# Graph convolutions as products of edge counts and rows: rows in two float32r parts instead of three bfloat16 parts, counts in bytes, and more target buckets done as products

## Chip, cores and metric

The kernel runs on one core of one Trainium2 chip. The metric is the device time of one execution in microseconds (us). Three runs of the kernel before gave a median of 4019.49 us (4014.2 to 4021.83).

## What is computed

`x` is 6250 nodes of 256 features, and 100,000 edges (`src`, `dst`, sorted by `dst`) join them. Four residual layers follow each other; the third of them, three graph convolutions, is the place of the change.

```python
edge_index = jnp.stack([src, dst])
x = x + _L0_gnn_ref(_layernorm(x), src, dst, edge_weight, ...)        # one weighted sum over edges
x = x + _L0_ffn_ref(_layernorm(x)[None], ...)[0]                      # mixture of 8 experts, the best 2
x = x + _L1_gnn_ref(_layernorm(x), W, b, gamma, beta, edge_index)     # three convolutions
x = x + _L1_ffn_ref(_layernorm(x)[None], ...)[0]                      # slice attention

# _L1_gnn_ref: self loops added, norm = dinv[row] * dinv[col]
for i in range(3):
    h = x @ W[i]
    h = jax.ops.segment_sum(h[row] * norm[:, None], col, num_segments=n) + b[i]
    x = jax.nn.relu(layernorm(h) * gamma[i] + beta[i])
```

## The kernel before

**Stages.** The 6250 nodes are 49 tiles of 128. In order of time: a prologue and the first layer's sum over edges, which POOL drives with 782 indirect gathers of 128 rows each (L908); routing; the experts (`experts`), bound to TensorE (PE); `combine`, which adds the expert outputs, normalises and makes the first convolution's rows `h * dinv` into `ACC` (SBUF) and `table` (DRAM); `layers_hybrid`, the three convolutions, called passes 1, 2 and 3; then attention and the projection. The last pass also computes the slice weights (softmax) of the attention for each finished group of node tiles.

**A pass.** The sum over edges is made in two ways side by side. The first `F` tiles of targets, called buckets, are made as dense products: a matrix `A` in DRAM (`kept_A`) holds, for each bucket, how often each source node points to each target. It is filled in earlier stages by POOL with indirect scatters (`edges`, L1796), one for each of the first `TD` tiles of 128 edges, 360 in all: `EARLY` of them while routing, most between the experts' blocks, the last `LATE` = 42 in `combine`, six ahead of each of seven copies. SP loads `A` in pieces of 7 source tiles (L2677), and PE multiplies each piece's 128x128 counts with the rows of its source tile (`dense`, L2775 and L2777). A bucket takes 49 such products, `F` is 23, 23 and 21 in the three passes: 67 x 49 = 3283 products. All other edges are gathered by POOL in tiles of 128 rows (L2736), and PE adds them up with one-hot matrices in groups of 8 tiles (`lanes`, L2795; `spread`, L2805); POOL may be `RG` = 24 tiles ahead of PE. There are 782 edge tiles in all, so a pass gathers 782 minus `TD`: 422, 422 and 454, together 1298.

**The rows in exact parts.** The counts are small whole numbers and exact in bfloat16; a float32 row is held as the sum of three bfloat16 rows. The first two lie side by side in the memory of `X` (`both`, 512 columns), the third in `third_h` (256 columns). So each product is two matmuls with the same weights: 128x512 and 128x256. ScalarE (ACT) and VectorE (DVE) make the parts, by 21 lots of two or three tiles in each pass (`rests`, `second_parts`, `third_parts`). DVE adds each finished bucket to `ACC` with two additions (`dense_sum`, L3021 and L3023).

**What sets the order.** No scheduler: every engine runs its own loop over steps `s`, one for each gathered tile. `Pass.quota(s)` says how many products PE has issued by step `s`, spread evenly up to step `END`; `Pass.GROUPS` gives each pair of node tiles a step `at`, and the normalisation, ReLU, transposes, the next product with `W` and the store into the next table come at fixed distances behind it (`nodes`, `turns`, `products`, `scaled_rows`, `store`). A pass's first gather waits until all stores of the pass before have landed.

Of the kernel before, what the change touches and what calls it, by code (L numbers as in the profile page):

```python
# [14 lines left out]
BF16 = mybir.dt.bfloat16  # L15
I32 = mybir.dt.int32
# [59 lines left out]
RG = 24  # L76
MAXDEG = 64
# [67 lines left out]
WIDE, NARROW = Pass(23, 754, 3, 10, AHEAD_MM, 0), Pass(21, 734, 7, 14, AHEAD_MM, 0)  # L145
PASSES = {1: Pass(23, 754, 3, 10, 0, 9), 2: WIDE, 3: NARROW}
# [18 lines left out]
def build(nc, ins, out, dram):  # L165
    with ExitStack() as top:
# [9 lines left out]
        c = dict(ident=sb("ident", [P, P]), eps=sb("eps", [P, 1]), valid=sb("valid", [P, NT]), ACC=sb("ACC", [P, NT + 1, AW]),  # L176
                 mvx=sb("mvx", [P, NT, 2]), rsx=sb("rsx", [P, NT]))
        with ExitStack() as g:
            c.update(
                lane=sb("lane", [P, P], F32, g), X=sb("X", [P, NT, D], F32, g),  # L180
                ones_row=sb("ones_row", [P, NT], F32, g),
                step_src=sb("step_src", [P, STEPS + R], I32, g), step_dst=sb("step_dst", [P, STEPS + AHEAD], F32, g),
# [7 lines left out]
                     s_moved=[sem(f"a_moved{k}") for k in range(NG)])  # L190
            moe = dict(
# [6 lines left out]
            d = dict(place=sb("place_d", [P, TD], I32, g), one=sb("one_d", [P, TD], BF16, g), s_ed=sem("d_ed"), s_ix=sem("d_ix"),  # L198
# [10 lines left out]
def prologue(nc, ins, dram, c, sb, pb, sem):  # L209


    with ExitStack() as ctx:
# [29 lines left out]
        bad = sb("bad", [P, 8], F32, ctx)  # L242
# [125 lines left out]
        def _(v):  # L368
# [23 lines left out]
            def strand(t):  # L392
# [39 lines left out]
                elif t == 6:  # L432
# [3 lines left out]
                    v.tensor_scalar(bad[:, 5:6], head[:, TD // G:TD // G + 1], float(F * P), None, ALU.is_ge)  # L436
                    v.tensor_scalar(bad[:, 7:8], head[:, TM // G:TM // G + 1], float(FN * P), None, ALU.is_ge)
# [585 lines left out]
def first_steps(nc, ins, dram, c, moe, d, sb, pb, sem):  # L1023
# [3 lines left out]
    with ExitStack() as ctx:  # L1027
# [9 lines left out]
            dsd=sb("dsd_r", [P, NT], F32, ctx), zero=sb("zero_r", [P, PC, P], BF16, ctx), bank=[pb(f"bank_r{k}", ctx) for k in range(8)],  # L1037
# [1032 lines left out]
def two_parts(c):  # L2070

    return c["X"][:, :, :].rearrange("p t d -> p (t d)").bitcast(BF16).rearrange("p (t d) -> p t d", d=2 * D)


def convolutions(nc, ins, out, dram, c, moe, d, sb, pb, sem):
    with ExitStack() as ctx:
        w = sb("w_g", [P, LAYERS, KD, D], F32, ctx)
        vec = sb("vec_g", [P, 3, LAYERS, D], F32, ctx)  # L2080
        b = dict(
            w=w, vec=vec, stat=sb("stat_g", [P, TG, 6], F32, ctx),
# [22 lines left out]
        d = dict(s_piece=c["s_moved"][0:AB], s_rest=sem("h_rest"), s_second=sem("h_second"), s_third=sem("h_third"),  # L2105
# [3 lines left out]
        with nc.If(apart > 0):  # L2109
            with ExitStack() as own:  # L2110
                b.update(z=sb("z_p", [P, TG, D], F32, own), xin=sb("xin_p", [P, TG, D], F32, own),
                         xt=sb("xt_p", [P, TG, D], F32, own))
                ring_tiles(c["ring"], "p", sb, own)
                layers_apart(nc, dram, c, b, q)
            slices_apart(nc, ins, dram, c, e, bank, sb)
        with nc.Else():
            with ExitStack() as own:
                b.update(z=sb("z_h", [P, 2, D], F32, own), xin=sb("xin_h", [P, 2, D], F32, own),
                         xt=sb("xt_h", [P, 2, D], F32, own))
                d.update(rows=sb("rows_h", [P, RG, D], F32, own), hot=sb("hot_h", [P, 2 * GB, LOW], F32, own), mid=sb("mid_h", [P, 2, D], F32, own),  # L2120
                         spread=place, first=two_parts(c)[:, :, 0:D], second=two_parts(c)[:, :, D:2 * D], both=two_parts(c),
                         third=sb("third_h", [P, NT, D], BF16, own),
                         rest=[c[name][:, 0:3 * D].rearrange("p (t d) -> p t d", d=D) for name in ("step_dst", "step_w")],
                         piece=sb("piece_h", [P, AB, PC, P], BF16, own), bank=bank)
# [6 lines left out]
                         red=sb("red_h", [P, 2, 3, HEADS], F32, own), sdx=sb("sdx_h", [P, 2], F32, own))  # L2131
                layers_hybrid(nc, ins, dram, c, b, d, e, q)
        with ExitStack() as own:
            e.update(mo=sb("mo", [P, PAIRS, D], F32, own), far=sb("far", [P, BEYOND, HEADS_W], F32, own))
# [112 lines left out]
def combine(nc, ins, dram, c, moe, d, b, e, q, bank, sb, sem):  # L2247

    w, vec, xin, xt, pT, pM = b["w"], b["vec"], b["xin"], b["xt"], b["pT"], b["pM"]
    with ExitStack() as ctx:  # L2250
        mv, sd = sb("mv_c", [P, 2, TG, 2], F32, ctx), sb("sd_c", [P, 2, TG], F32, ctx)
        rs, nb = sb("rs_c", [P, 2, TG], F32, ctx), sb("nb_c", [P, 2, TG], F32, ctx)
        got = sb("got_c", [P, GOT, 2, TG, D], F32, ctx)
# [41 lines left out]
        def _(g):  # L2295

            for k in range(NG):
# [4 lines left out]
                g.tensor_copy(two_parts(c)[:, k * TG:(k + 1) * TG, 0:D], c["ACC"][:, k * TG:(k + 1) * TG, 0:D]).then_inc(c["s_hd"], 1)  # L2302
# [66 lines left out]
        def _(v):  # L2369
            def added(g):  # L2370
                v.wait_ge(s_got[g % GOT], 32 * (g // GOT + 1))
                for k in range(2):
                    for u in range(TG):
# [3 lines left out]
                        v.scalar_tensor_tensor(out=c["X"][:, t, :], in0=got[:, g % GOT, k, u, :], scalar=moe["wt"][:, k, t:t + 1],  # L2377
# [213 lines left out]
def layers_hybrid(nc, ins, dram, c, b, d, e, q):  # L2591
# [56 lines left out]

    def parted():
# [3 lines left out]
        for l in range(1, LAYERS):  # L2653
            p, steps = PASSES[l], []
            for j, g in enumerate(ORDER):
                at = min(s for s in range(p.TD, ET) if p.quota(s) >= p.MM - (PT - 1 - j) * PC) + 2
                ready = max(p.GROUPS[p.group_of(t)][2] for t in range(g * PC, g * PC + PC)) + 13
# [5 lines left out]
    NP = len(PARTS)  # L2663

    def part(o):

        g, a, z = PARTS[o % NP]
        return slice(g * PC + a, g * PC + z), d["rest"][o % 2][:, 0:z - a, :]

    with nc.Block() as block:  # L2670
        @block.sync
        def _(sp):
            def piece(n):
                i, k = piece_of(n) // PT, ORDER[n % PT]
# [918 lines left out]
```

## Time and profile before

| | us |
|---|---|
| median of 3 runs | 4019.49 |
| profiled execution, own time | 4022.68 |
| its span | 4020.7 |
| passes 1 to 3, first gather to the end of the last softmax | 2056.8 to 3930 |
| PE busy, whole span | 3335.8 (83%) |
| POOL busy, whole span | 2640.3 (66%) |
| mean granted TensorE clock | 0.914 |

Busy times are those of the profiled execution. A matmul's end is modelled and matmuls overlap, so the mean of one row is longer than what one adds to a train of them; the busy time of a group in a view by stretches is a union and counts overlaps once. Idle time of an engine that nothing waits for costs nothing.

### The profile page before, as it was taken

What the parts mean: (1) busy time and instruction counts of PE and PEld (TensorE: products, weight loads), DVE (VectorE), ACT (ScalarE), POOL (GpSimd) and SP (SyncE); (2) the same over time, 40 slices, a digit from 0 to 9 for tenths busy, and PEclk for the clock granted to TensorE, in tenths of its full rate; (3) what the DMA queues carried; (4) which work ended last, traced back from release to release, by engine and by line L of the source; (5) the groups of instructions that cost most, each with busy time, mean ns of one, the idle gap of its engine ahead of it and who ended that gap; (6) DMA issues with size and microseconds to landing.
All of it is one profiled execution on the core that took longest, in us unless ns stands there. A gap on an engine that the chain in (4) does not pass through costs nothing. (4 is left out here: it accounts for less than half of the span.)

```text
span 4020.7 us, 53015 instructions
## 1 busy us (share of the span) xinstructions
PE 3335.8 (83%) x18159; PEld 2365.7 (59%) x18159; DVE 1910.3 (48%) x5605; ACT 1022.1 (25%) x2263; POOL 2640.3 (66%) x2692
## 2 busy tenths in 40 slices
PE   1666676766679999999659999889999699999869
PEld 1445454545458888888535566455555355665547
DVE  5577775554561111111563333624333556767763
ACT  1333333333302222222431111311111312323320
POOL 5777777777536666666477777667777577766600
PEclk6788877888889999999879999999999799999979
DMA  6544444444236666666646666556666365555533
GB/s 183 154 153 155 140 157 156 143 156 144 77 102 198 200 198 200 215 206 208 245 130 187 194 189 195 154 154 184 190 186 193 111 189 179 177 173 175 162 133 109
DMA packets 373994, 679.12 MB, mean 169 GB/s; under 512 B 79775, under 2 KB 268742, under 8 KB 372950
## 3 DMA queue, kind: packets, MB, share of 16 engines
q1 hardware_dynamic: 242726, 361.58, 27.3%
q0 software_dynamic: 121440, 300.42, 25.5%
q10 hardware_dynamic: 9552, 13.63, 1.0%
q8 instruction: 151, 2.47, 0.2%
q14 instruction: 125, 1.02, 0.1%
HBM read 566.78 MB, written 108.61 MB: 168 GB/s over the span
## 5 line engine op out<-in xcount | busy, mean ns | idle before, releaser
L2736 POOL DMA_INDIRECT rows_h<-table,step_src x1298 | 1278.4, 985 | 501.0 <-issue 391.8
L2775 PE MATMUL bank_g<-X,piece_h 128*128 128x512 bf16 x3283 | 1087.8, 380 | 0.0
L908 POOL DMA_INDIRECT rows_r<-table,step_src x782 | 752.7, 963 | 241.9 <-issue 216.3
L2777 PE MATMUL bank_g<-third_h,piece_h 128*128 128x256 bf16 x3283 | 896.1, 273 | 0.0
L933 PE MATMUL bank_r<-rows_r,hots_r 128*128 128x257 f32 x1564 | 519.5, 485 | 342.0 <-ACT rows_r L918 341.4
L933 PEld LDWEIGHTS bank_r<-rows_r,hots_r 128*128 128x128 f32 x1564 | 353.9, 239 | 482.8 <-ACT rows_r L918 402.6
L2775 PEld LDWEIGHTS bank_g<-X,piece_h 128*128 128x128 bf16 x3283 | 321.9, 98 | 366.6 <-issue 13.1
L918 ACT ACTIVATE rows_r<-rows_r,step_w 128x256 f32<-128x256 f32 x782 | 342.0, 498 | 612.2 <-DMA rows_r<-table,step_src 612.2
L1796 POOL DMA_INDIRECT kept_A<-one_d,place_d x360 | 356.3, 990 | 113.4 <-issue 108.5
L944 DVE TENSOR_SCALAR hots_r<-lane,step_dst 128x128 f32<-128x128 f32 x782 | 225.9, 306 | 372.7 <-PE bank_r L933 362.0
L1912 PE MATMUL pH_e<-xe_e,w_e 128*128 128x256 f32 (+1 forms) x1824 | 374.6, 364 | 2.3 <-DMA b_e<-in_L_ffn_b 2.3
L1923 PE MATMUL pY_e<-w_e,h_e 128*128 128x256 f32 x1680 | 373.7, 380 | 0.0
L2777 PEld LDWEIGHTS bank_g<-third_h,piece_h 128*128 128x128 bf16 x3283 | 321.9, 98 | 75.2 <-issue 14.4
L1912 PEld LDWEIGHTS pH_e<-xe_e,w_e 128*128 128x128 f32 x1824 | 326.5, 191 | 43.2 <-issue 2.7
L1923 PEld LDWEIGHTS pY_e<-w_e,h_e 128*128 128x128 f32 x1680 | 315.9, 191 | 40.9
L1889 ACT ACTIVATE h_e<-pH_e,prm_e 128x256 f32<-128x256 f32 (+1 forms) x456 | 183.8, 454 | 583.8 <-PE pH_e L1912 583.8
L2795 PE MATMUL bank_g<-rows_h,hot_h 128*32 128x256 f32 x2596 | 179.6, 393 | 74.0 <-issue 49.3
L1867 DVE TENSOR_SCALAR xe_e<-pT_e,prm_e 128x256 f32<-128x256 f32 (+1 forms) x114 | 54.3, 518 | 347.9 <-PE pT_e L1900 347.9
L1942 POOL DMA_INDIRECT y<-y_e,moe_put x105 | 104.8, 998 | 167.8 <-DVE y_e L1879 150.7
L3021 DVE TENSOR_TENSOR ACC<-bank_g,ACC 128x256 f32<-128x256 f32 x67 | 28.4, 425 | 380.9 <-PE bank_g L2777 380.7
L1879 DVE TENSOR_TENSOR y_e<-pY_e,b_e 128x256 f32<-128x256 f32 x105 | 40.1, 420 | 313.2 <-PE pY_e L1923 313.2
L977 DVE SCALAR_TENSOR_TENSOR ACC<-bank_r,mask,ACC 128x257 f32 x392 | 170.5, 476 | 14.8 <-issue 8.9
(392 smaller groups left out, 3989.4 us busy)
## 6 DMA issues: line engine op xcount, KB each, us to landing
w_e<-in_L_ffn_W SPq DMA_DIRECT2D x114, 1024.0 KB
piece_h<-kept_A SPq DMA_DIRECT2D x469, 224.0 KB
kept_A<-zero_r SPq DMA_DIRECT2D x161, 224.0 KB
rows_h<-table,step_src POOLq DMA_INDIRECT x1298
got_c<-y SPq DMA_DIRECT2D x14, 896.0 KB, 9.8
kept_sw<-vec_g SPq DMA_DIRECT2D x49, 256.0 KB
rows_r<-table,step_src POOLq DMA_INDIRECT x782, 2.8
table<-ACC SPq DMA_DIRECT2D x48, 256.0 KB, 3.3
```

The source lines that it names most:

```text
L908: nc.gpsimd.indirect_dma_start(out=r["rows"][:, x, 0:D], out_offset=None, in_=r["table"][:, :], in_offset=bass.IndirectOffsetOnAxis(ap=c[" ...
L918: act.activation(r["rows"][:, x, 0:D], r["rows"][:, x, 0:D], ACT.Copy, scale=c["step_w"][:, k:k + 1]).then_inc(r["s_scaled"], 1)
L933: pe.matmul(psum[k // G % len(psum)][:, 0:AW], r["hots"][:, k % HOTS, :], r["rows"][:, k % R, 0:AW], start=(k % G == 0), stop=(k % G == G ...
L944: v.tensor_scalar(r["hots"][:, k % HOTS, :], c["lane"][:, :], c["step_dst"][:, k:k + 1], None, ALU.is_equal).then_inc(r["s_hot"], 1)
L1796: nc.gpsimd.indirect_dma_start(out=dram["A"][:, :], out_offset=bass.IndirectOffsetOnAxis(ap=d["place"][:, col:col + 1], axis=0), in_=d["on ...
L1889: a = act.activation(h[:, k, 0:w], pH[j][:, n * BR:n * BR + w], ACT.Gelu, bias=prm[:, b % 2, 2 * KD + k:2 * KD + k + 1])
L1912: mm = pe.matmul(pH[j][:, n * BR:n * BR + halves * P], w1[:, q, k, o:o + P], xe[:, b % 2, k, 0:halves * P], start=(k == 0), stop=(k == KD ...
L1923: mm = pe.matmul(pY[m][:, 0:D], h[:, j, m * P:(m + 1) * P], w2[:, q, j, :], start=(j == 0), stop=(j == HJ - 1))
L2736: nc.gpsimd.indirect_dma_start(out=d["rows"][:, x, :], out_offset=None, in_=tables[l - 1][:, :], in_offset=bass.IndirectOffsetOnAxis(ap=c[ ...
L2775: pe.matmul(pD[o % 2][:, :], d["piece"][:, n % AB, x % PC, :], d["both"][:, t, :], start=(x == 0), stop=False)
L2777: mm = pe.matmul(pD[o % 2][:, 0:D], d["piece"][:, n % AB, x % PC, :], d["third"][:, t, :], start=False, stop=(x == NT - 1))
L2795: mm = pe.matmul(sums_bank(l, m)[k:k + LOW, 0:D], d["hot"][:, i % (2 * GB), :], d["rows"][:, i % RG, :], start=(i % GP == 0), stop=(i % GP ...
```

## The change

The row parts become two, both float32r (a 4-byte type whose value is rounded on writing), side by side in one access: one matmul of 128x512 for each product instead of two. `A` holds bytes; ACT turns each loaded piece of 7 x 128 bytes a partition into float32r weights (`conversions`, three buffers `counts`). The two halves of a bucket's sum are added by one reduction. The parts take more memory, so finished bucket rows no longer keep a slot of `ACC` each: four slots are used in turns (`slot`, `TURN`), the rows go to the table and are read back (`rows_back`), a bucket's own rows enter by a product with the identity (`own`), and in pass 3 the results go to `x2` and come back at the end (`final`, `finals_back`). Buckets: 27, 27 and 23 (`TD` 424, 424, 360), so 77 x 49 = 3773 products, 71 of the buckets with one more for the own rows; gathers 358, 358 and 422, together 1138; scatters 424, of them 56 in `combine` (8 ahead of each copy) and 44 while routing. POOL may be 16 tiles ahead instead of 24. The chunks of 7 source tiles are taken in natural order. The count of equal edges looks 48 neighbours ahead in steps of 4 instead of 64 in steps of 8.

```diff
-RG = 24
-MAXDEG = 64
+RG = 16
+MAXDEG = 48
-AB = 4
-ORDER = (0, 1, 4, 5, 2, 3, 6)
+AB, CV = 4, 3
+ORDER = (0, 1, 2, 3, 4, 5, 6)
-EARLY = (10, 33)
-LATE = 42
+EARLY = (16, 44)
+LATE = 56
-SEEN, SHIFTS, COUNTING = 64, 8, (4, 12, 19, 25)
+SEEN, SHIFTS, COUNTING = 48, 4, (4, 12, 19, 25)
-WIDE, NARROW = Pass(23, 754, 3, 10, AHEAD_MM, 0), Pass(21, 734, 7, 14, AHEAD_MM, 0)
-PASSES = {1: Pass(23, 754, 3, 10, 0, 9), 2: WIDE, 3: NARROW}
+WIDE, NARROW = Pass(27, 754, 3, 10, AHEAD_MM, 0), Pass(23, 734, 5, 14, AHEAD_MM, 0)
+PASSES = {1: Pass(27, 754, 3, 10, 0, 9), 2: WIDE, 3: NARROW}
+LT, TURN = 19, 4
+RINGED = {1: FN + 1, 2: FN + 1, 3: FN}
+def slot(l, t):
+    return LT + t % TURN if t < RINGED[l] else t
...
@@ TensorE, dense
                     if m % PC == 0:
-                        pe.wait_ge(d["s_piece"][n % AB], MOVED + 16 * (n // AB + 1))
+                        pe.wait_ge(d["s_conv"], n + 1)
                     t = ORDER[x // PC] * PC + x % PC
-                    pe.matmul(pD[o % 2][:, :], d["piece"][:, n % AB, x % PC, :], d["both"][:, t, :],
-                              start=(x == 0), stop=False)
-                    mm = pe.matmul(pD[o % 2][:, 0:D], d["piece"][:, n % AB, x % PC, :], d["third"][:, t, :],
-                                   start=False, stop=(x == NT - 1))
+                    sums = pD[o % 2][:, :].rearrange("p (k d) -> p k d", k=2)
+                    if x == 0 and i < RINGED[l]:
+                        pe.matmul(sums, d["own"][:, :], both.both(i), start=True, stop=False)
+                    mm = pe.matmul(sums, d["counts"][:, n % CV, x % PC, :], both.both(t),
+                                   start=(x == 0 and i >= RINGED[l]), stop=(x == NT - 1))
@@ ScalarE
+            def conversions(last):
+                for n in range(turned_pieces[0], last):
+                    act.wait_ge(d["s_piece"][n % AB], MOVED + 16 * (n // AB + 1))
+                    if n >= CV:
+                        act.wait_ge(d["s_used"], n - CV + 1)
+                    act.activation(d["counts"][:, n % CV, :, :], d["piece"][n % AB][:, :, :], ACT.Copy).then_inc(d["s_conv"], 1)
+                turned_pieces[0] = max(last, turned_pieces[0])
...
-                        if l == 1 and s == p.TD + k + 1:
-                            second_parts(k)
-                        if s == SPLIT[l][k] + 2:
-                            second_parts(l * NP + k)
-                        if s == SPLIT[l][k]:
+                        if s == FIRSTS[l][k]:
                             first_parts(l, k)
+                    conversions(converted(l, min(s, ET)))
@@ VectorE, dense_sum
+                    v.tensor_reduce(c["ACC"][:, slot(l, i), 0:D], pD[o % 2][:, :].rearrange("p (k d) -> p d k", k=2), AX.X, ALU.add).then_inc(d["s_sum"], 2)
@@ SyncE
+            def finals_back():
+                sp.wait_ge(d["s_final"], FINAL + 16 * len(FINALS))
+                sp.wait_ge(e["s_un"], NARROW.FIRST[FINALS[-1] + 1])
+                sp.dma_start(c["ACC"][:, 0:FN, 0:D], dram["x2"].rearrange("(p t) d -> p t d", p=P)[:, 0:FN, :]).then_inc(d["s_back"], 16)
...
             attend_loads(sp, ins, e)
+            finals_back()
```

How the instructions move is shown at three places. On PE, where pass 2 ends and pass 3's first products are issued (`bank_g` are the accumulators, `rows_hl` the two parts, `counts_h` the turned pieces); before:

```order
L2805 MATMUL bank_g<-mid_h,place_d 128x256
L2749 MATMUL bank_g<-ident,xin_h 128x128 x4
L2759 MATMUL bank_g<-w_g,xt_h 128x256 x4
L2814 MATMUL bank_g<-w_g 128x256 x4
L2775 MATMUL bank_g<-X,piece_h 128x512
L2777 MATMUL bank_g<-third_h,piece_h 128x256
```

and now, where pass 1 ends and pass 2 begins:

```order
L2871 MATMUL bank_g<-w_g,xt_h 128x256 x4
L2889 MATMUL bank_g<-rows_hl,own_h 128x512
L2890 MATMUL bank_g<-rows_hl,counts_h 128x512 x40
L2908 MATMUL bank_g<-rows_h,hot_h 32x256 x8
L2890 MATMUL bank_g<-rows_hl,counts_h 128x512 x9
```

The pair of matmuls of each product has become one, and a bucket begins with the one for its own rows.

On ACT, in the middle of pass 2, the work on the node groups; before:

```order
L2896 ACTIVATE sd_g<-mv_g,eps 128x2
L2902 ACTIVATE xin_h<-z_h 128x256 x2
L2908 ACTIVATE xt_h<-bank_g 128x256 x2
L2914 ACTIVATE ACC<-bank_g,dinv 128x256 x2
L2896 ACTIVATE sd_g<-mv_g,eps 128x2
```

and now:

```order
L3016 ACTIVATE xin_h<-z_h 128x256 x2
L3022 ACTIVATE xt_h<-bank_g 128x256 x2
L3048 ACTIVATE counts_h<-piece_h_27496 128x896
L3048 ACTIVATE counts_h<-piece_h_27497 128x896
L3030 ACTIVATE ACC<-bank_g,dinv 128x256 x2
L3048 ACTIVATE counts_h<-piece_h_27498 128x896
L3010 ACTIVATE sd_g<-mv_g,eps 128x2
```

The turning of pieces stands between the steps of the groups, in one queue with them.

On POOL, at the end of `combine` (the scatters into `A` and the copy of 7 tiles of rows into their first part); before:

```order
L1796 DMA kept_A<-one_d,place_d 25165824x1 x6
L2302 CAST X<-ACC 128x7x256
```

and now:

```order
L1814 DMA kept_A<-one_d,place_d 29360128x1 x8
L2349 CAST rows_hl<-ACC 128x1792
```

Each of the seven copies has eight scatters ahead of it instead of six.

## Rows read from the trace of the kernel before

**Rows 1.** Stretches: us, busy PE, PEld, DVE, ACT, POOL (x count), clock, DMA, GB/s

```profile
1163.00:1945.00 782.00, 756.50 (x3724) 667.47 (x3724) 107.84 (x292) 185.05 (x457) 483.08 (x495) 0.99 0.60 199
2056.80:2598.00 541.20, 503.08 (x3434) 300.79 (x3434) 236.91 (x612) 88.05 (x205) 412.90 (x422) 0.97 0.62 184
2598.00:2631.50 33.50, 19.43 (x81) 11.57 (x82) 21.08 (x50) 13.06 (x28) 0.06 (x1) 0.75 0.07 24
2631.50:3171.20 539.70, 502.08 (x3442) 300.74 (x3440) 222.99 (x605) 83.08 (x201) 411.37 (x422) 0.99 0.62 183
3171.20:3196.40 25.20, 13.04 (x40) 8.33 (x40) 7.77 (x20) 5.93 (x14) 0.01 (x1) 0.64 0.08 27
3196.40:3465.30 268.90, 258.79 (x1639) 152.75 (x1640) 156.07 (x406) 60.14 (x81) 205.84 (x207) 0.98 0.60 181
3465.30:3830.90 365.60, 351.75 (x2186) 211.60 (x2183) 254.36 (x657) 118.81 (x155) 248.25 (x247) 0.99 0.55 167
3830.90:3930.00 99.10, 59.06 (x244) 42.50 (x245) 62.11 (x160) 20.07 (x30) 0.00 (x0) 0.76 0.32 125
```

**Rows 2.** POOL in order of time, in pass 2: start, us, instruction, idle before

```profile
2899.22 0.95 POOL L2736 DMA_INDIRECT rows_h<-table,step_src  x1 [0.30 <-issue]
2900.47 0.94 POOL L2736 DMA_INDIRECT rows_h<-table,step_src  x1 [0.30 <-issue]
```

**Rows 3.** What ended POOL's idle time before its gathers L2736: us, times

```profile
  PE bank_g L2795: 50.6, 27
```

**Rows 4.** Waits: engine, tile and line, who for: us in total, times, longest

```profile
DVE place_d L3002 <- PE bank_g L2795: 242.0, 81, 18.7
...
ACT w_g L2960 <- DVE w_g L3171: 216.9, 49, 9.7
```

**Rows 5.** Products alone (tile piece_h), pass 2 and end of pass 3: PE, PEld

```profile
2631.50:3171.20 539.70, 378.37 (x2238) 218.70 (x2236) 0.99 0.62 183
3465.30:3830.90 365.60, 191.34 (x1090) 106.37 (x1087) 0.99 0.55 167
```

**Rows 6.** Costliest groups, L3549: busy us, mean ns, idle before

```profile
L3549 PE MATMUL bank_g<-mo,X 128*128 128x256 f32 x256 | 55.7, 379 | 1.8 <-PEq L3392 1.8
```

**Rows 7.** Loads and matmuls by line: duration min/median/max ns, first and last start

```profile
L2775 PEld LDWEIGHTS bank_g<-X,piece_h x3283: 96/98/152, 2084.9 to 3793.7; 128*128 128x128 bf16 x194
...
L3549 PEld LDWEIGHTS bank_g<-mo,X x256: 186/190/190, 3928.3 to 4010.9; 128*128 128x128 f32 x128
```

**Rows 8.** ACT L2920, today's first parts: min/median/max ns and forms

```profile
L2920 ACT ACTIVATE X<-ACC x42: 612/624/843, 2563.9 to 3196.6; 128x512 bf16<-128x512 f32 x28, 128x768 bf16<-128x768 f32 x14
```

**Rows 9.** DVE by line: a reduction (min/median/max ns); a half bucket added (busy, mean, idle)

```profile
L3174 DVE TENSOR_REDUCE red_h<-w_g x49: 651/667/686, 3274.7 to 3885.2; 128x8 f32<-128x512 f32 x49
...
L3021 DVE TENSOR_TENSOR ACC<-bank_g,ACC 128x256 f32<-128x256 f32 x67 | 28.4, 425 | 380.9 <-PE bank_g L2777 380.7
```

**Rows 10.** POOL in order of time: routing (two waits), and between two experts' blocks

```profile
1120.49 0.24 POOL L1732 IOTA token<- 128x98 f32 x1 [9.83 <-ACTq L1714]
...
1167.93 0.98 POOL L1934 DMA_INDIRECT tok_e<-tokens,moe_inv  x1 [16.48 <-POOLq L1714]
...
1510.26 1.01 POOL L1942 DMA_INDIRECT y<-y_e,moe_put  x1 [3.01 <-DVE y_e L1879]
```

**Rows 11.** PE's idle time before L1900, the experts' first matmul of a block

```profile
  DMA tok_e<-tokens,moe_inv: 35.9, 10
```

**Rows 12.** POOL in order of time, end of combine and start of pass 1

```profile
2031.41 1.68 POOL L2302 CAST X<-ACC 128x1792 bf16<-128x1792 f32 x1 [5.11 <-ACT ACC L2350]
2033.25 0.98 POOL L1796 DMA_INDIRECT kept_A<-one_d,place_d  x1 [0.16 <-issue]
2034.54 0.96 POOL L1796 DMA_INDIRECT kept_A<-one_d,place_d  x1 [0.30 <-issue]
...
2049.70 1.68 POOL L2302 CAST X<-ACC 128x1792 bf16<-128x1792 f32 x1
2056.83 0.99 POOL L2736 DMA_INDIRECT rows_h<-table,step_src  x1 [5.44 <-issue]
```

More of the change, by code:

```diff
@@ L15 @@
 BF16 = mybir.dt.bfloat16
+F32R = mybir.dt.float32r
+U8 = mybir.dt.uint8
 I32 = mybir.dt.int32
@@ L2119, in convolutions @@
                          xt=sb("xt_h", [P, 2, D], F32, own))
[L2120 to L2124, printed above, removed]
+                d.update(rows=sb("rows_h", [P, RG, D], F32, own), hot=sb("hot_h", [P, 2 * GB, LOW], F32, own),
+                         mid=c["step_off"][:, 256:256 + 2 * D].bitcast(F32).rearrange("p (k d) -> p k d", k=2), spread=place,
+                         piece=[nc.alloc_sbuf_tensor_at(f"piece_h{k}", [P, PC, P], U8, offset=at) for k, at in enumerate(
+                             [c["moe_at"] + k * PC * P for k in range(AB - 1)] + [c["src_at"]])],
+                         own=nc.alloc_sbuf_tensor_at("own_h", [P, P], F32R, offset=c["place_at"] + 8 * P),
+                         counts=sb("counts_h", [P, CV, PC, P], F32R, own), bank=bank)
+                d.update(parts=c["parts"])
                 spare = w[:, :, :, :].rearrange("p l k d -> p (l k d)")
@@ L2663, in layers_hybrid, with part, back, nth_back @@
     NP = len(PARTS)
-    def part(o):
-        g, a, z = PARTS[o % NP]
-        return slice(g * PC + a, g * PC + z), d["rest"][o % 2][:, 0:z - a, :]
+    both = d["parts"]
+    def part(k):
+        g, a, z = PARTS[k]
+        return g * PC + a, g * PC + z
+    BACK = [k for k in range(NP) if part(k)[0] < RELOADED]
+    assert all(part(k)[1] <= RELOADED for k in BACK)
+    FIRSTS = {l: [max(x + (3 if n in BACK else 0) - n for n, x in enumerate(SPLIT[l][:k + 1])) + k for k in range(NP)] for l in SPLIT}
+    LOADED = 2 * len(BACK) + 1
+    RAW = [(d["s_raw"], 0), (d["s_final"], MOVED), (d["s_back"], 3 * 16)]
+    def back(n):
+        s, base = RAW[n % 3]
+        return s, base + 16 * (n // 3 + 1)
+    def nth_back(l, k):
+        return (l - 1) * len(BACK) + BACK.index(k)
+    FINAL, BACKED = (RAW[x][1] + 16 * len(range(x, LOADED, 3)) for x in (1, 2))
+    def part_of(t):
+        return next(k for k in range(NP) if part(k)[0] <= t < part(k)[1])
+    def stored(l, t):
+        return TAB + 16 * (TILES * (l - 1) + PASSES[l].group_of(t) + 1)
+    FINALS = [k for k, (t, _, _) in enumerate(LAST_OF) if t < FN]
+    def converted(l, s):
+        return min(used(l, s - 1) + CV, PIECED)
     with nc.Block() as block:
@@ L2912, in scaled_rows @@
                 act.wait_ge(q["M"], l * NT + PASSES[l].FIRST[k] + n + 1)
+                if t >= TURN and t < RINGED[l]:
+                    act.wait_ge(q["tab"], stored(l, t + n - 1 - TURN))
                 for u in range(n):
[L2914 removed]
+                    act.activation(c["ACC"][:, slot(l, t + u), 0:D], pM[u], ACT.Copy, scale=dinv(t + u)).then_inc(q["h"], 1)
             def first_parts(l, k):
[L2917 to L2925 removed]
+                a, z = part(k)
+                if k in BACK:
+                    act.wait_ge(*back(nth_back(l, k)))
+                    rows = both.place(a, z)
+                else:
+                    act.wait_ge(d["s_used"], earlier(l + 1)[2] - PT + 1 + k // 3)
+                    act.wait_ge(q["h"], l * NT + max(PASSES[l].FIRST[PASSES[l].group_of(x) + 1] for x in range(a, z)))
+                    rows = c["ACC"][:, a:z, 0:D]
+                act.activation(both.firsts(a, z), rows, ACT.Copy).then_inc(d["s_first"], 1)
+            def conversions(last):
[5 more added lines that the diff above has]
+                turned_pieces[0] = max(last, turned_pieces[0])
+            turned_pieces = [0]
+            act.activation(d["own"][:, :], c["ident"][:, :], ACT.Copy).then_inc(d["s_first"], 1)
             for l in range(1, LAYERS):
@@ new lines, in second_parts @@
+            def second_parts(l, k):
+                a, z = part(k)
+                if l == 0:
+                    v.wait_ge(c["s_hd"], PARTS[k][0] + 1)
+                else:
+                    v.wait_ge(d["s_first"], 1 + (l - 1) * NP + k + 1)
+                rows = both.place(a, z) if l > 0 and k in BACK else c["ACC"][:, a:z, 0:D]
+                v.tensor_tensor(both.seconds(a, z), rows, both.firsts(a, z).bitcast(F32), ALU.subtract).then_inc(d["s_third"], 1)
+                rested[0] = l * NP + k + 1
```

167 lines of the change are left out of this document (104 added, 63 removed).

## The prediction

> **What bounds the kernel now.** I read the stretches first, cut where a pass's gathers begin and end, then POOL's gathers, then PE's products in the same stretches, then what ACT and DVE wait for.
>
> The stretches [rows 1] say which engine sets each stage. In the experts PE is busy 756.5 of 782.0 us. In passes 1 and 2 PE is busy 503.1 of 541.2 and 502.1 of 539.7, so both PE and POOL look full, and the gathers decide: in order of time one starts 1.25 us behind the other with nothing but 0.30 of issue between them [rows 2], and 422 in 539.7 us are 1.279 each. So a pass costs its gathers, and then a turn-over of 33.5 or 25.2 us with POOL idle. Pass 3 has two parts: 207 gathers in 268.9 us, 1.299 each, and 247 in 365.6, 1.480 each, with PE busy 351.8 of 365.6. There PE is the bound; all that POOL waits for PE's release of row slots is 50.6 us, 27 times [rows 3]. DVE and ACT are not: DVE waits 242.0 us for gathered groups and ACT 216.9 us for the softmax's subtraction [rows 4].
>
> The products are most of PE's load: 378.4 us for 2238 matmuls in pass 2 and 191.3 us for 1090 in the end of pass 3 [rows 5], so 338 to 351 ns for a pair of 768 columns.
>
> **Gathers.** 64 fewer in passes 1 and 2 each. At 1.25 that is 80.0 us, at the pass's own mean 81.9; I take 81 for each, **-162**, if PE keeps up and the turn-overs stay.
>
> **Products.** 1323 in each of these passes instead of 1127, and 24 for own rows. No row shows a float32r matmul. From below, a column as in bfloat16: 338 ns x 512/768 = 225 ns. From above, a column as in float32: the 256 columns of one float32 matmul add 55.7 us / 256 = 218 ns to a train [rows 6], so 436 ns for 512. I take 225: that the rows have to be split in two exact parts says that this type holds fewer bits than float32, as bfloat16 does, and what makes a float32 column dear is then not asked for; bfloat16 is the nearer row. The upper end is a rival below.
>
> With 225, pass 2 asks PE for 1347 x 0.225 = 303 us and at most the other 502.1 - 378.4 = 124: 427 us beside 459 of gathers. PE is fuller than that where the products are spread (up to step 754), but no fuller than now: a step has 3.89 products of 225 ns, 0.87 us, where it had 2.76 pairs of 338, 0.93. So POOL keeps the pace. What the shorter ring (16 rows' tiles for 24) costs is nothing as long as PE stays within 8 tiles, 10 us.
>
> A product's weights are float32r too, and these load more slowly: 190 ns against 98 as medians [rows 7]. They are covered: the train of 218 ns a matmul has such a load in every matmul [rows 6, 7]. The Trainium skill, TensorE: Matmul & The Clock Gate, section Weight-path perf modes — Fast Weight Load (FWL) and DoubleRow, says that the fast load is only on for types other than FP32; the 98 against 190 agrees. By it the load would weigh against the change; the train of 218 ns says that it is hidden, and the rival that it is not stands below.
>
> **Pass 3.** 32 fewer gathers, 422, and 1127 products with 23 own ones for 1029 pairs. In the first 207 steps PE has less to do than now (2.91 x 0.225 = 0.65 us of products a step for 2.44 x 0.35 = 0.85), so 268.9 us stay. By then 40 + 207 x 2.906 = 641 products are out; 486 and some 10 own ones remain, 112 us at 225 ns where 191.3 stood. PE's other work there, 351.8 - 191.3 = 160.4 us, stays (the softmax of the groups), with the 13.9 us of idle time: 286 us for 215 gathers, 1.33 each. Bounds: 1.25 (POOL alone, 269 us) and 1.480 (nothing gained, 318 us). Pass 3 is then 268.9 + 286 = 555 for 634.5: **-79.5**, between -97 and -48.
>
> **ACT.** 539 pieces of 896 elements are turned. First parts took 612 ns for 512 and 843 for 768 [rows 8], so 843 + 128 x 231/256 = 958 ns, 181 us in pass 2 on top of 83.1 [rows 1], less some dozens of us for second parts that fall away: under 264 of 459. In pass 3 154 us on top of 179, 333 of 555. Bounds: 612 ns if bytes read faster; from 2.0 us each ACT would be the bound. Three buffers hold 21 products, 5 to 7 steps. What is behind a waiting ACT now includes the weights of PE: the second rival. I cost this at nothing, covered by those 21 products.
>
> **DVE.** A bucket costs one reduction over 512, 667 ns, for two additions of 425 [rows 9]; third parts go. DVE gets lighter by some tens of us in each pass, off the path, as it waits for PE: nothing.
>
> **Earlier stages.** 64 more scatters. Routing gets 11 of them, 6 ahead of a wait of 9.83 us and 5 ahead of one of 16.48 [rows 10], which cover 1.3 us each: nothing. In the experts 39 more of 1.28 us go into some 50 blocks; POOL waits 3.01 us for the block's results [rows 10], PE waited 35.9 us in all for tokens, 10 times [rows 11]: **+2**, from 0 to 8. In `combine` the last two copies each have two more scatters ahead: the copy at 2031.41 had to wait for its rows, then POOL runs without a gap to 2051.4, and pass 1 begins 5.4 us later [rows 12]; 4 x 1.28 = **+5**, from 0 to 8. Clearing half the bytes of `A`, loading half the bytes of each piece and counting over 48 neighbours instead of 64 are off the path: nothing, from -12.
>
> **The tail.** SyncE's queue now has the reload of 23 tiles, 2.9 MB, between the last loads and the last five stores of weights; at the 125 to 173 GB/s of these stretches [rows 1] that is 17 to 23 us beside a tail of 99.1. It is issued before the tail's chain needs its stores, so **+3**, from 0 to 15. Turn-overs: the last group's chain is the same, nothing; a row reload (buckets up to 23) is done before the last group.
>
> **Sum.** -162 - 79.5 + 2 + 5 + 3 = -231.5. Against the profiled execution's own 4022.7 us that is 3791; this one stood 3 us above the median of the runs, so the forecast is **3788**. Its bounds together reach from 3745 to 3840.
>
> **Rivals.**
>
> *A float32r column costs what a float32 column does* (436 ns a product), slower. Then passes 1 and 2 are 1347 x 0.436 + 124 = 711 us for 541.2 and 539.7, pass 3 is 1150 x 0.436 + 250 (its 610.5 busy less 1029 pairs of 0.35) = 751 for 634.5: +170, +171, +117, and +10 for the rest, about 4490. For it: 4 bytes are read for each column, and the only 4-byte columns in the trace, 218 ns for 256, go at that pace. Against it: the two parts, above. It decides from a price of (1715 - 498) / 3844 = 317 ns on, where 498 is PE's other work in the three passes and 1715 their gathers' time now. Chance 0.10.
>
> *The weight load is not hidden*: 225 + 92 = 317 ns, just that price, so no change, 4020 to 4035. For it, the longer load; against it the train in which such loads cost nothing [rows 6, 7]. The rule of the Trainium skill named above is what this case would rest on. Chance 0.03.
>
> *PE waits for turned pieces.* ACT works in order: behind an exponential that waits for DVE up to 9.7 us [rows 4] stand conversions, and PE has only three pieces in hand; ACT itself may not run ahead of PE any more, so the softmax's chain ACT, DVE, PE gets tighter. If each of 49 softmaxes costs PE 1 to 2 us and each of 50 groups in passes 1 and 2 the same, POOL is held by the shorter ring: +50 to +150, 3840 to 3940. For it: ACT's 216.9 us of such waits. Against it: DVE reaches these steps ahead of PE, as its own wait of 242.0 us for PE shows. Chance 0.14.
>
> *The guards.* The bounds on degrees and on bucket borders are narrower; if the data failed one, the program would take its general path, for which no row gives a time, far slower. Chance under 0.01.
>
> **Numbers.** The forecast has 0.70, waiting for pieces 0.14, the dear column 0.10, the weight load 0.03, better than 3745 (earlier stages gain) 0.03. The range of eight in ten: 3745 to 3890, the forecast's bounds and the nearer part of the second case. A run of this kernel can tell about 0.2%, 8 us: faster 0.87, the same 0.02, slower 0.11.
>
> **What would show it.** The product's matmul row: a train of some 220 ns each, and PE at 410 to 430 us in pass 2. Gathers 1.25 to 1.28 us apart in passes 1 and 2, gather stretches of 459 us and 555 us. Conversions of about 960 ns. Pass 1 begins some 7 us later. Wrong it would be if PE waited for `counts_h`, if POOL waited for PE in passes 1 and 2, or if a product took over 317 ns.

## The result and the profile after

The kernel after the change takes 3921.91 us (median of 8 runs, 3915.65 to 3927.59); the kernel before 4019.79 (8 runs, 4014.20 to 4024.57). The ratio is 0.9755, 95% interval 0.9744 to 0.9765: 98 us faster, where 232 were forecast, and outside the range that was given.

The stretches of the kernel after, cut as before where gathers begin and end: us, busy PE, PEld, DVE, ACT, POOL (x count), granted clock, DMA share, GB/s. They answer to [rows 1].

```profile
2072.30:2540.90 468.60, 439.14 (x2407) 330.69 (x2407) 199.24 (x534) 236.63 (x365) 345.41 (x358) 0.97 0.57 168
2540.90:2569.30 28.40, 16.31 (x55) 10.86 (x56) 15.32 (x34) 10.14 (x22) 0.00 (x0) 0.64 0.09 28
2569.30:3023.90 454.60, 434.84 (x2393) 326.51 (x2391) 187.98 (x520) 234.94 (x364) 345.81 (x358) 0.99 0.58 172
3023.90:3050.40 26.50, 10.94 (x40) 6.81 (x40) 12.52 (x28) 8.15 (x18) 0.03 (x2) 0.69 0.09 30
3050.40:3739.80 689.40, 581.80 (x2887) 398.73 (x2888) 407.62 (x1048) 336.42 (x403) 421.63 (x422) 0.94 0.46 137
3739.80:3916.00 176.20, 133.64 (x584) 109.91 (x583) 86.82 (x227) 14.49 (x21) 0.00 (x0) 0.87 0.40 145
```

Passes 1 and 2 did what was forecast: 468.6 and 454.6 us for 541.2 and 539.7, 454.6 / 358 = 1.27 a gather in pass 2. Pass 3 did the reverse: 689.4 us for 634.5, 1.63 a gather. No engine is full there: PE is busy 581.8 of 689.4, POOL 421.6, ACT 336.4. So the stage is set by waits. Those of the pass's last 536 us, from 3204 us on (engine, tile and line, who for: us in total, times, longest):

```profile
PE bank_g L2946 <- DVE w_g L3294: 43.9, 19, 3.9
PE bank_g L2938 <- DVE step_dst L3285: 20.2, 9, 4.2
PE bank_g L2938 <- DVE step_w L3285: 19.3, 9, 2.6
...
DVE rsx L3277 <- ACT sdx_h L3074: 77.2, 18, 9.2
DVE mv L3303 <- ACT w_g L3083: 59.3, 22, 6.0
DVE rs_g L3210 <- ACT sd_g L3010: 41.8, 18, 6.7
...
ACT counts_h L3048 <- PE bank_g L2890: 128.8, 69, 8.7
ACT vec_g L3090 <- PE bank_g L2955: 88.3, 36, 6.4
ACT step_w L3079 <- PE bank_g L2938: 38.8, 20, 3.1
```

Read upwards it is a circle. ACT waits for PE, at its conversions (L3048) and at the copies of PE's transposes (L3079, L3090); DVE waits 178.3 us for ACT's roots and exponentials; PE waits 83.4 us in its three rows for DVE's rows (L3285) and the cleared logits (L3294). The same circle once, in order of time (start, us, instruction, idle before):

```profile
3428.60 0.95 ACT L3048 ACTIVATE counts_h<-piece_h 128x896 fp32r<-128x896 uint8 x1 [0.95 <-PE bank_g L2890]
3428.77 0.60 PE L2955 MATMUL bank_g<-ident,sw_h 128*128 128x128 f32 x4
...
3429.46 0.58 ACT L3090 ACTIVATE vec_g<-bank_g 128x512 f32<-128x512 f32 x1
...
3430.05 1.28 ACT L3074 ACT_TABLE_LOAD   x1
...
3431.35 0.30 ACT L3074 ACTIVATE sdx_h<-mvx,eps 128x2 f32<-128x2 f32 x1
3431.67 0.17 DVE L3277 RECIPROCAL rsx<-sdx_h 128x2 f32<-128x2 f32 x1 [2.88 <-ACT sdx_h L3074]
...
3433.30 0.40 DVE L3285 TENSOR_SCALAR step_w<-ACC,mvx,rsx 128x256 f32<-128x256 f32 x1
...
3433.75 0.44 PE L2938 MATMUL bank_g<-ident,step_dst 128*128 128x128 f32 x2 [1.95 <-DVE step_w L3285]
...
3434.44 0.60 ACT L3079 ACTIVATE step_w<-bank_g 128x512 f32<-128x512 f32 x1 [2.80 <-PE bank_g L2938]
```

ACT had to wait 0.95 us for PE's product before it turned a piece (3428.60). Then it worked without a pause through that conversion, a copy of four transposes and an ACT_TABLE_LOAD of 1.28 us, up to the root that DVE waited 2.88 us for. DVE's rows came 1.95 us late for PE, and ACT waited 2.80 us for PE again.

Before the change the waits of pass 3 ran the other way: ACT waited for DVE, and DVE for PE. Of the 242.0 us that DVE waited for PE's groups in the three passes [rows 4], 103.1 lie in pass 3. By line there, before (3196 to 3831 us; busy us, mean ns, then the idle time before and what ended it):

```profile
L2960 ACT ACTIVATE w_g<-w_g 128x512 f32<-128x512 f32 x43 | 27.1, 630 | 193.3 <-DVE w_g L3171 193.3
...
L3002 DVE TENSOR_SCALAR place_d<-lane,target 128x128 f32<-128x128 f32 x54 | 16.2, 301 | 103.2 <-PE bank_g L2795 103.1
...
L3148 DVE RECIPROCAL rsx<-sdx_h 128x2 f32<-128x2 f32 (+1 forms) x23 | 3.7, 162 | 23.8 <-ACT sdx_h L2951 23.8
```

and the same waits in the whole pass 3 after:

```profile
DVE rsx L3277 <- ACT sdx_h L3074: 98.3, 22, 9.2
...
DVE place_d L3129 <- PE bank_g L2908: 12.9, 3, 6.7
...
ACT w_g L3083 <- DVE w_g L3300: 8.3, 3, 4.7
```

Two things in the change tie ACT to PE. Conversions wait for PE's use of the buffer three pieces back. And the copies, which ACT used to take 8 steps behind PE's step, now come one step behind; this edit is in the change too, and neither the excerpt above nor the prediction speaks of it:

```diff
+            def after(s):
+                return s + (1 if s < FLUSH else 8)
-                    if s == at + TURNS + 8:
+                    if s == after(at + TURNS):
```

The products themselves: a train of 11 in pass 2 (start, us, instruction), then by line their weight loads and the conversions (minimum, median and maximum ns, first and last start), with who waited for a conversion (us, times).

```profile
2699.74 2.74 PE L2890 MATMUL bank_g<-rows_hl,counts_h 128*128 128x512 f32 x11
```

```profile
L2890 PEld LDWEIGHTS bank_g<-rows_hl,counts_h x3773: 186/188/338, 2098.0 to 3691.2; 128*128 128x128 f32 x199
```

```profile
L3048 ACT ACTIVATE counts_h<-piece_h x539: 932/952/957, 2075.4 to 3685.4; 128x896 fp32r<-128x896 uint8 x180
...
  PEld bank_g L2890: 0.2, 1
```

A train of 11 lasts 2.74 us; without the last one's 0.395 (its median) that is 2.345 / 10 = 0.234 us each, for 0.225 forecast. A conversion takes 952 ns, for 958 forecast, and all that PE waited for one is 0.2 us, once, at a weight load.

### The profile page after: what moved, and what is told of

The parts are those of the page before. It is cut to its first block and busy times, and to the rows that moved or that the text cites. A ratio compares the mean times of both kernels' runs of the same rounds, so it can differ in the third digit from the quotient of the medians.

```text
span 3916.0 us, 47650 instructions
## 1 busy us (share of the span) xinstructions
PE 3171.4 (81%) x15077; PEld 2457.2 (63%) x15077; DVE 1814.7 (46%) x5408; ACT 1474.6 (38%) x2746; POOL 2542.8 (65%) x2596
## 5 line engine op out<-in xcount | busy, mean ns | idle before, releaser
L2848 POOL DMA_INDIRECT rows_h<-table,step_src x1138 | 1112.9, 978 | 560.7 <-issue 354.9
L2890 PE MATMUL bank_g<-rows_hl,counts_h 128*128 128x512 f32 x3773 | 1013.9, 415 | 0.0
L2890 PEld LDWEIGHTS bank_g<-rows_hl,counts_h 128*128 128x128 f32 x3773 | 716.4, 191 | 177.7 <-issue 23.7
L3048 ACT ACTIVATE counts_h<-piece_h 128x896 fp32r<-128x896 uint8 x539 | 510.0, 950 | 473.3 <-PE bank_g L2890 469.8
L1814 POOL DMA_INDIRECT kept_A<-one_d,place_d x424 | 425.7, 1004 | 132.8 <-issue 126.9
L2908 PE MATMUL bank_g<-rows_h,hot_h 128*32 128x256 f32 x2276 | 159.0, 396 | 70.9 <-issue 37.1
L1960 POOL DMA_INDIRECT y<-y_e,moe_put x105 | 104.7, 997 | 126.4 <-DVE y_e L1897 110.0
L3157 DVE TENSOR_REDUCE ACC<-bank_g 128x256 f32<-128x512 f32 x71 | 49.0, 690 | 263.0 <-PE bank_g L2890 242.7
L2908 PEld LDWEIGHTS bank_g<-rows_h,hot_h 128*32 128x32 f32 x2276 | 62.5, 111 | 151.0 <-issue 128.3
```

The costliest lines, as they stand in the source:

```text
L1814: nc.gpsimd.indirect_dma_start(out=dram["A"][:, :], out_offset=bass.IndirectOffsetOnAxis(ap=d["place"][:, col:col + 1], axis=0), in_=d["on ...
L2848: nc.gpsimd.indirect_dma_start(out=d["rows"][:, x, :], out_offset=None, in_=tables[l - 1][:, :], in_offset=bass.IndirectOffsetOnAxis(ap=c[ ...
L2890: mm = pe.matmul(sums, d["counts"][:, n % CV, x % PC, :], both.both(t), start=(x == 0 and i >= RINGED[l]), stop=(x == NT - 1))
L2908: mm = pe.matmul(sums_bank(l, m)[k:k + LOW, 0:D], d["hot"][:, i % (2 * GB), :], d["rows"][:, i % RG, :], start=(i % GP == 0), stop=(i % GP ...
L3048: act.activation(d["counts"][:, n % CV, :, :], d["piece"][n % AB][:, :, :], ACT.Copy).then_inc(d["s_conv"], 1)
```

## The experiments

All times are to be compared with 3921.9 (the change). Where no interval is given, the kernel ran once. Stretches "pass 3" run from its first gather's start to its last one's end.

**Is it the coupling, ACT's time, the price or the ring?**

`e1_free`: in pass 3 conversions write a buffer that PE doesn't read.

```diff
-                    if m % PC == 0:
+                    if m % PC == 0 and l < LAYERS:
                         pe.wait_ge(d["s_conv"], n + 1)
...
-                    if n >= CV:
+                    last3 = n >= earlier(LAYERS)[2]
+                    if last3:
+                        act.wait_ge(d["s_used"], earlier(LAYERS)[2])
+                        act.wait_ge(d["s_conv"], n)
+                    elif n >= CV:
...
-                    act.activation(d["counts"][:, n % CV, :, :], d["piece"][n % AB][:, :, :], ACT.Copy).then_inc(d["s_conv"], 1)
+                    act.activation(d["counts"][:, 0 if last3 else n % CV, :, :], d["piece"][n % AB][:, :, :], ACT.Copy).then_inc(d["s_conv"], 1)
```

> Pass 3 alone is altered: ACT still turns all 161 pieces, but into a buffer that PE doesn't read there, waiting for the load of the piece and not for PE; PE multiplies by what lies in the other two buffers, without a wait. So the third convolution's products are left wrong. If ACT's wait for PE (in-order coupling ACT, DVE, PE) is what lost pass 3, its gathers take about 567 us for 689 (269 for the first 207, then PE's 284 of work and 14 idle), the run 3790 to 3820 and PE's products there some 250 ns each for 292. If it is the 0.95 us that each conversion takes of ACT, over 3870. If it is the product's own price or the shorter ring of row tiles, 3900 or more.

Measured: 3862.18 us, pass 3 624.4. Price and ring fall as the main cause; the coupling is there, but only half of what was expected came back (pass 3 is 65.0 us shorter). ACT still waited for PE's transposes, from 3204 to 3680 us 119.8 us at the copies of the weights (L3090 in the change) and 59.2 at those of the rows (L3079).

`e2_none`: no conversions in pass 3 at all, and no waits for them on PE and SyncE.

```diff
-                conversions(converted(LAYERS, min(s, ET)))
```

> Pass 3 alone is altered: its 161 pieces are loaded but not turned, PE multiplies by what pass 2 left in the three buffers (the third convolution's products are wrong). Beside the run with free conversions this takes ACT's 153 us away too. Coupling: the same 3790 to 3820, within 15 us of that run. ACT's own time: at least 30 us below that run. Product's price or ring: 3890 or more.

Measured: 3858.87, pass 3 610.9. ACT's 140 us less of work (191.7 busy for 331.5) give 13.5 us of pass 3, where the freedom from waits in e1 gave 65.0: its waits are the larger part.

`e3_lag2`: conversions and copies two steps later in ACT's order (`LAG3` is 2).

```diff
-                return s + (1 if s < FLUSH else 8)
+                return s + (1 + LAG3 if s < FLUSH else 8)
...
-                conversions(converted(LAYERS, min(s, ET)))
+                conversions(converted(LAYERS, min(s - LAG3, ET)))
```

> In pass 3 ACT takes each conversion, and the two copies of PE's transposes, two steps later in its order, so that it may run two steps (about 2.5 us) further ahead of PE; nothing else is changed. Coupling: DVE's waits for roots and exponentials (178 us from 3204 us on) shrink by a third or more, 3860 to 3895. If the pieces are then turned too late, PE waits for counts_h and the time is 3925 to 3960. Price or ring: 3915 to 3930, no change.

Measured: 3823.90 (4 runs, 3817.09 to 3829.78), ratio to the kernel before 0.9517 (0.9501 to 0.9533). It gained more than expected. Its pass 3:

```profile
3052.40:3637.00 584.60, 550.64 (x2878) 384.89 (x2878) 405.62 (x1046) 333.78 (x401) 428.30 (x422) 0.98 0.54 161
```

Its waits there from 3204 us on, to be held against those shown above:

```profile
PE bank_g L2947 <- DVE w_g L3295: 7.7, 8, 1.8
PE bank_g L2939 <- DVE step_dst L3286: 4.0, 5, 1.0
...
DVE rsx L3278 <- ACT sdx_h L3075: 49.9, 14, 6.9
DVE mv L3304 <- ACT w_g L3084: 17.9, 9, 4.6
DVE rs_g L3211 <- ACT sd_g L3011: 15.1, 14, 3.5
...
ACT counts_h L3049 <- PE bank_g L2891: 74.7, 54, 3.3
```

The same instructions, 104.8 us less. DVE waits 82.9 us for ACT where it waited 178.3, and PE's waits for DVE are nearly gone. ACT loads its tables as often, 86 times for 87 (78 before the change), so the loads are not the cause. PE's busy time fell as well, by 31 us with the same work: the granted clock of the stretch is 0.98 of the full 2.4 GHz where it was 0.94. Over these runs the clock is lower where pass 3 is longer: 0.92 and 602.1 us busy in e10 below, 0.95 and 577.3 in e6, 0.97 and 560.8 in e5.

`e4_before16`: the kernel before with the shorter ring (`RG = 16`).

> The kernel before with its ring of 16 tiles of gathered rows for 24. If the shorter ring is what lost pass 3 (POOL may run 8 tiles less ahead of PE), its gathers take over 670 us for 634.5 and the run 4050 or more. By the coupling it is within 10 us of 4020: POOL's gathers end up to 13 us later, the tail is shorter by as much.

Measured: 4025.61 (ratio 1.0010, 1.0000 to 1.0019). Its pass 3 is 14.7 us longer, its tail (from POOL's last gather to the end) 179.0 us for 189.8: POOL is held two groups ahead of PE instead of three, and so ends its gathers later for the same end.

**Which of the two halves?**

`e5_convlag`: of e3's diff the line on conversions alone.

> Of the two halves of the run that gained 98 us, the first alone: conversions of pass 3 two steps later in ACT's order, the copies of the transposes where the change put them (one step behind PE's step). If both waits for PE count, it lies between the change (3922) and that run (3824), near the run with free conversions: 3850 to 3880. If the conversions alone did it, 3815 to 3835; if the copies alone, 3910 to 3930.

Measured: 3874.02 (0.9635, 0.9619 to 0.9651), pass 3 629.5.

`e6_turnlag`: of e3's diff the line on copies alone.

> The second half alone: the copies of PE's transposes two steps later, conversions where the change put them. If a conversion's wait for PE holds ACT anyway, a later copy gains little: 3890 to 3925. If the copies' wait is the dearer one, 3830 to 3870.

Measured: 3915.38 (0.9737, 0.9713 to 0.9760), pass 3 670.8. So pass 3 gains 59.9 us by the one, 18.6 by the other and 104.8 by both. Where one wait goes, ACT stands at the other: its conversions waited 206.6 us for PE in e6, and its copies 147.5 in e5 (L3090 105.1, L3079 42.4). Both had to go.

`e7_free8`: e1, with the copies 8 steps behind again.

```diff
-                return s + (1 if s < FLUSH else 8)
+                return s + 8
```

> Conversions of pass 3 free of PE (into a buffer that PE doesn't read there; the third convolution's products are wrong) and the copies of the transposes 8 steps behind PE's step, as before the change: ACT waits for PE in neither. What is then left of the gap to the forecast's 555 us of gathers is not the coupling. If products cost 225 ns as forecast, 550 to 565 and 3785 to 3800; if the 232 ns of a train and the ends of trains count, 570 to 585 and 3800 to 3820.

Measured: 3873.66, pass 3 636.2; the expectation fell. Now PE waits for the copies, which stand behind exponentials in ACT's order, and at those ACT waits 116.6 us for DVE (3204 to 3640 us):

```profile
PE bank_g L2946 <- ACT step_w L3083: 24.4, 7, 4.7
PE bank_g L2938 <- ACT vec_g L3094: 13.0, 6, 3.2
```

So earlier copies were needed, and one step was too early.

`e8_lag4`: conversions 4 steps later, copies 5 behind (`min(s - 4, ET)`, `s + 5`).

> Conversions four steps later and the copies five steps behind PE's step. If more freedom for ACT still pays, 3800 to 3818. If a piece is now turned too late for PE, PE waits for counts_h and it is 3830 to 3870.

Measured: 3826.74 (0.9519, 0.9503 to 0.9535), pass 3 584.1, the same as two steps, so neither of the two expected cases.

**What does ACT's own time cost?** In these a conversion is preceded by another of the same piece into the same buffer.

```diff
+                    if n >= earlier(LAYERS)[2]:
+                        act.activation(d["counts"][:, n % CV, :, :], d["piece"][n % AB][:, :, :], ACT.Copy).then_inc(d["s_twice"], 1)
+                        twice[0] += 1
+                        act.wait_ge(d["s_twice"], twice[0])
                     act.activation(d["counts"][:, n % CV, :, :], d["piece"][n % AB][:, :, :], ACT.Copy).then_inc(d["s_conv"], 1)
```

`e9_twice12` (with `<`, on the change):

> The change with every conversion of passes 1 and 2 made twice (378 more of 0.95 us, 359 us of ACT's time; the output is unchanged). If conversions cost nothing there, as the prediction had it, because POOL sets these passes: 3915 to 3940, gathers 455 to 470 us a pass. If ACT's order holds PE there as in pass 3, over 3960, and POOL waits for PE.

Measured: 3937.42 (0.9796, 0.9775 to 0.9816); passes 1 and 2 grew by 9.9 and 5.6 us with ACT busy 406.2 and 395.9. Some 4% of the added ACT time came through.

`e10_twice3` (on the change) and `e11_lag2_twice3` (on e3):

> The change with every conversion of pass 3 made twice (161 more of 0.95 us, 153 us). If ACT stands in the chain that sets pass 3, a third or more of it comes back in the time: 3970 to 4075. If ACT's time is beside it, within 15 us of 3922.

> The same doubling on the version with conversions and copies two steps later in pass 3 (3824). If that version took ACT out of the chain, at most 40 us are added, 3824 to 3865; if it only shortened the waits, as much as without it, 3870 or more.

Measured: 3981.14, pass 3 745.3, 55.9 more; and 3861.46, pass 3 623.5, 38.9 more, both of some 153 us added (161 x 0.95). Of added ACT time over a third comes through with the change's order and a quarter with e3's. Time taken away gives less: 13.5 of 140 us in e2, 3.6 of some 139 in e14 beside e13.

**The product's price and what is left.**

`e12_lag2_bf16`: e3 with each product's operands read as bfloat16.

```diff
-                    mm = pe.matmul(sums, d["counts"][:, n % CV, x % PC, :], both.both(t),
+                    mm = pe.matmul(sums, d["counts"][:, n % CV, x % PC, :].bitcast(BF16).rearrange("p (n k) -> p n k", k=2)[:, :, 1], both.halves(t),
```

> The version two steps later, with each product's operands read as bfloat16, the upper halves of the same words (so the rows lose bits, and the output with them). If the float32r product's 232 ns in a train is its type's price (its weight load of 191 ns), a train has 216 ns, pass 3 is 15 to 25 us shorter and passes 1 and 2 are unchanged, as POOL sets them: 3797 to 3812. If reading every second half word is slower, a train is over 232 ns and the time is above 3824. First products of a train after a float32 matmul, 390 ns and more, stay as long if they hold that matmul's work.

Measured: 3812.80; pass 3 581.4, 3.2 us shorter where 15 to 25 were expected: the expectation fell. A stretch of pass 2, and the loads:

```profile
2699.67 2.20 PE L2894 MATMUL bank_g<-rows_hl,counts_h 128*128 128x512 bf16 x9
```

```profile
L2894 PEld LDWEIGHTS bank_g<-rows_hl,counts_h x3773: 96/97/152, 2103.8 to 3584.6; 128*128 128x128 bf16 x199
```

(2.20 - 0.387) / 8 = 0.227 us each. The 216 ns of the expectation are two thirds of a pair in a train of the kernel before, which starts 0.325 us behind the one before it (eight pairs in 2.60 us):

```profile
2799.72 0.38 PE L2775 MATMUL bank_g<-X,piece_h 128*128 128x512 bf16 x1
...
2802.32 0.38 PE L2775 MATMUL bank_g<-X,piece_h 128*128 128x512 bf16 x1
```

The load halves, 97 ns for 188, and the product falls by 7 ns: most of the load was hidden. Whether the other 11 ns are the two-part rows or the skipped half words isn't told apart.

`e13_free3` and `e14_none3`: e1 and e2 with the copies three steps behind (`s + 3`).

> Pass 3 with conversions free of PE (into a buffer that PE doesn't read there; the third convolution's products are wrong) and the copies of the transposes three steps behind PE's step, where they neither waited for PE much nor held it. What this lacks against the version two steps later (its pass 3: 584.6 us) is what is left of the conversions' wait. If the coupling is used up there, 575 to 590 us of gathers and PE busy some 545 of them; if half of the missing 30 us to the forecast's 555 is still the wait, 560 to 572.

> The same without any conversion in pass 3 (PE multiplies by what pass 2 left in the buffers; wrong products). If ACT's 153 us still stand in the chain by a quarter, as the doubling said, 545 to 560 us; if PE's own work sets it (550 us busy), 565 to 585 as in the run beside it.

Measured: 3821.57 and 3817.05; pass 3 lies where the two expectations have PE's own work set it. Pass 3 of e14:

```profile
3063.10:3636.90 573.80, 547.01 (x2884) 386.60 (x2885) 407.30 (x1047) 190.87 (x244) 424.55 (x422) 0.98 0.55 164
```

Without any conversion it is 573.8 us (577.4 in e13), PE busy 547.0 of them. So PE's own work is most of it, and what conversions still cost in e3's 584.6, by waits and time together, is some 7 to 11 us. These are single runs, and e3's four lie 12.7 us apart.

`e15_late98`: 42 scatters of the experts moved into `combine` (`LATE = 98`).

> The change with 42 of the scatters of the experts moved behind them, into the combine (98 there for 56), so that the experts have three fewer than before the change. If the 39 more scatters are what made the experts 8 to 15 us longer, they take 770 to 777 us again from the first gather of tokens to the last scatter of results, and the combine grows by some 54 us: 3955 to 3980 in all. If it is something else (writes of single bytes, the shared memory), the experts stay at 780 or more.

Measured: 3958.75; the time up to pass 1's first gather grows by 45.2 us in the combine. The experts take 776.6 us from the first gather of tokens to the last scatter of results, for 781.8 in the change and 773.4 before: 5.2 of their 8.4 us of growth go with the scatters, and the cause of the other 3.2 is open.

## Why the prediction missed, step by step

Profiled spans: 4020.7 before, 3916.0 after, 104.7 less. The terms, in us:

| term | forecast | measured |
|---|---|---|
| gathers of pass 1 / pass 2 | -81 / -81 | -72.6 / -85.1 |
| turn-overs | 0 | -5.1, +1.3 |
| pass 3 | -79.5 | +54.9 |
| up to the experts / experts / combine | 0 / +2 / +5 | -0.5 / +8.4 / +7.6 |
| tail | +3 | -13.6 |

**Gathers** held: POOL sets passes 1 and 2, and PE is busy 434.8 us in pass 2 where 427 were forecast. POOL waited for PE 14.0 us, all in pass 1 (0.3 before): a sign of being wrong that the prediction names, at a small size, in the pass that took 468.6 us for 459.

**Products** were priced 225 ns and took 234 in a train. The 225 came near by luck: it is two thirds of a mean of 338 ns that holds the ends of trains, and the pairs inside a train, 325 ns, would have given 217. The rivals of the dear column (436) and of the weight load that isn't hidden (317) fell. Float32r weights load in 188 ns, like float32 (190, [rows 7]), where bfloat16 took 97 in e12; the product was 7 ns shorter with them. The Trainium skill, TensorE: Matmul & The Clock Gate, section Weight-path perf modes — Fast Weight Load (FWL) and DoubleRow, says that the fast load is on for types other than FP32. In these rows float32r loads as FP32 does.

**ACT** is the step that failed. "I cost this at nothing, covered by those 21 products": the duration was right, and PE waited 0.2 us for a piece in all. But the cover was counted for PE only. The wait runs the other way: three buffers bind ACT to PE, and what stands behind a conversion in ACT's order, roots and exponentials, is bound with it. In passes 1 and 2 that cost little: ACT waited 272.1 us for PE at its conversions there, and the gathers still took 923.2 us for twice 459 forecast. In pass 3 the softmax's chain needs ACT's lead over PE. The second cause is an edit that the prediction didn't price, the copies one step behind PE. Together they are 104.8 us of the 134.4 by which pass 3 missed: e3 eases both, and nothing else.

**Pass 3** missed by 29.6 us more (584.6 in e3 for 555). Some 11 of these are the shorter ring's shift between pass 3 and the tail (below; e3's tail is 178.3 us for 189.8), and 7 to 11 are what conversions still cost. The remaining 7 to 11 are put down to PE's work: PE is busy 544.4 to 547.0 us in e13 and e14, where the forecast made it some 509 (250 + 1150 x 0.225). Of these 35 to 38 us the price of a product is 10. The others fit a slip in the prediction's "PE's other work there, 351.8 - 191.3 = 160.4 us, stays": the pairs' busy time that it took away, 350 ns each, holds the ends of trains (325 inside one), an estimated 26 us over 1029 pairs, and those ends stay. No run alters them alone. Nor does one test another edit by itself: in pass 3 the groups now start 5 steps behind their bucket for 7 (`NARROW`).

**The rival** *PE waits for turned pieces* came true in its second half, "ACT itself may not run ahead of PE any more", with a time in its 3840 to 3940. It had 0.14, against it being DVE's 242.0 us of waits for PE [rows 4], of which 103.1 lay in pass 3. That lead went with the freedom of ACT: in e7, with conversions free of PE and copies 8 steps behind, DVE waits 72.2 us for the groups in pass 3, where the change has 12.9. It was evidence about the kernel before, and the change took its cause away. Of the rival, PE's waits for pieces and the cost in passes 1 and 2 did not come, so that its time fits is in part luck: pass 3 alone lost about what the rival spread over three passes.

**The small terms.** The experts are 8.4 us longer for 2, of which e15 gives 5.2 to the scatters. The tail is 13.6 shorter; e4 shows 10.9 of that with nothing but the shorter ring, as the other side of a pass 3 whose gathers end later. So some 11 of pass 3's 54.9 are, by that run, no loss of time.

## What to carry to other kernels

When work with a wait is put on an engine that works in order, price not only whether its consumer gets it in time, but what stands behind that wait and whose lead it ends: a buffer ring binds the producer to its consumer as well. A lead seen in the old profile is no cover if the change removes what made it; and it is to be read in the stage that needs it (103.1 us in pass 3, not 242.0). Where two waits tie the same engine, taking one away shows little (59.9 and 18.6 us here); both gave 104.8, and two steps' shift in the order was enough: that version, e3, takes 0.9517 (0.9501 to 0.9533) of the kernel before and beats the change too.

## What was not expected of the hardware

The first float32r product behind a float32 matmul has a record of its own kind. Behind the last of two L2918 it starts early and seems to last long: 4 products from 2703.76 take 1.29 us, where 4 in a train would take 3 x 0.234 + 0.395 = 1.10.

```profile
2703.41 0.70 PE L2918 MATMUL bank_g<-step_off,place_d 128*128 128x256 f32 x2
2703.76 1.29 PE L2890 MATMUL bank_g<-rows_hl,counts_h 128*128 128x512 f32 x4
```

With bfloat16 (e12) the same four start 0.54 us behind the start of the pair before them, not 0.35, and take 1.07 us, and both end 1.6 us behind it:

```profile
2703.43 0.70 PE L2922 MATMUL bank_g<-step_off,place_d 128*128 128x256 f32 x2
2703.97 1.07 PE L2894 MATMUL bank_g<-rows_hl,counts_h 128*128 128x512 bf16 x4
```

Both end alike, so I read the longer record as holding the tail of the matmul before it. With such records and the ends of trains, the mean busy time of a product (336.0 us for 1312 in pass 2, 256 ns each) is more than its price in a train.
